# The first pair of heads' matrices loaded and multiplied at the start of the kernel

## What was changed

The matrices of heads 0 and 1 are loaded by GpSimd ahead of its first in_w slice, no longer after all x tiles are normalised. Their 17 product steps and the evictions of these move into the head order of each engine. Their rows lie in bufB rows 12 to 14 and in pool3, not in pool2, where the x tiles land; the normalised tiles move to rows 8 to 11, the spilled router weights `cb9` from pool3 to pool2. Unit 2 of the head (whose PSUM bank the products use) waits for the last product, head 0's `w` for the last unit's eviction (in the place of the first product), and the first eviction into row 12 for the outputs of heads 0 and 1. The second stage starts at slot -12, not -22.

```diff
+FIRST_PAIR = (
+    ("pm", 0, 0), ("pm", 0, 1), ("pa", 0), ("pm", 0, 2), ("pb", 0, 0), ("pm", 0, 3), ("pc", 0),
+    ("pm", 0, 4), ("pb", 0, 1), ("pm", 0, 5), ("pd", 0), ("pm", 0, 6), ("pm", 0, 7), ("pm", 0, 8),
+    ("pm", 0, 9), ("pe", 0, 0), ("pe", 0, 1),
+)
+
+
+def first_needs(st):
+
+    if st[0] == "pm":
+        return [("pm", 0, st[2] - 1)] if st[2] else []
+    return {"pa": [("pm", 0, 0)], "pb": [("pa", 0)], "pc": [("pa", 0), ("pm", 0, 1)],
+            "pd": [("pc", 0), ("pm", 0, 2)], "pe": [("pc", 0), ("pm", 0, 9)]}[st[0]]
...
+    add(("mats", 0), "g", 7.0, [])
+    for n, st in enumerate(FIRST_PAIR):
+        deps = [("mats", 0)] if n == 0 else []
+        if n >= 2:
+            deps.append(("pev",) + FIRST_PAIR[n - 2])
+        deps += [("pev",) + d for d in first_needs(st)]
+        add(st, "p", 0.3, deps)
+        add(("pev",) + st, "v" if st[0] in ("pa", "pb", "pe") else "a", 0.7, [st])
+    for m in range(8):
+        for g in range(4):
+            dep[("unit", m, g)].append(("pev",) + FIRST_PAIR[-1])
+    free = {"dma": 2.0, "p": 0.0, "v": 4.0, "a": 0.0, "g": 2.0}
...
-    slots = {k: [0.0, []] for k in range(-22, 192)}
+    slots = {k: [0.0, []] for k in range(-12, 192)}
...
-    for i in range(8):
+    for i in range(1, 8):
         b = 12 * (2 * i - 3)
-        put(b - 11 if i > 1 else -22, 0.0, "mats", i)
-        lv = [b + 3 + 2 * l for l in range(10)] if i else [-22 + l for l in range(10)]
+        put(b - 11 if i > 1 else -12, 0.0, "mats", i)
+        lv = [b + 3 + 2 * l for l in range(10)]
         for l in range(10):
             put(lv[l], 0.24, "pm", i, l)
-        ex = [b + 6, b + 8, b + 8, b + 10, b + 12, b + 14, b + 16] if i else [
-            -20, -18, -17, -19, -16, -15, -14]
+        ex = [b + 6, b + 8, b + 8, b + 10, b + 12, b + 14, b + 16]
...
-    cb9 = pool3[0:9, :].bitcast(BF16)
+    cb9 = pool2[0:9, 0:2048]
...
-    for st in SSM:
+    for st in list(FIRST_PAIR) + SSM:
...
-        return bufB[:, (11 + t % 4) * D:(12 + t % 4) * D]
+        return bufB[:, (8 + t % 4) * D:(9 + t % 4) * D]
...
+        if h < 2:
+            c = 12 * D + h * 3072 + b * 128
+            return bufB[:, c:c + n * 128]
...
+        if h < 2:
+            c = 512 + h * 640 + b * 128
+            return pool3[:, :].bitcast(BF16)[:, c:c + n * 128]
...
+        if h < 2:
+            return blk(h, 20, 4)
...
+        def load_mats(i):
+
+            e.dma_start(out=blocks(i, 0, [[1, 640]]),
+                        in_=d_mats[:, 2 * i:2 * i + 2, 0:5].rearrange(
+                            "p a b c -> p a (b c)")).then_inc(s[f"mt{i % 2}"], 16)
+            e.dma_start(out=cpair(i, 0), in_=d_mats[:, 2 * i:2 * i + 2, 5]
+                        ).then_inc(s[f"mt{i % 2}"], 16)
+
+        load_mats(0)
...
-                if i == 0:
+                if i == 1:
                     e.wait_ge(s["a_norm"], NT)
                     e.wait_ge(s["v_st"], 5 * NT)
+                if i == 2:
+                    e.wait_ge(s["cbs"], 16)
...
-                    if i == 0:
-                        e.wait_ge(s["a_u"], 32)
...
+        for st in HEAD:
+            if st in o_pp:
+                products(st)
...
+                if n_u == 2:
+                    prepared(("pe", 0, 1))
...
+                if h == 0:
+                    e.wait_ge(s["a_u"], 32)
...
-            if st[0] == "st":
+            if st[0] == "pev":
+                products(st[1:])
+            elif st[0] == "st":
...
+                if (m, g) == (12, 0):
+                    e.wait_ge(s["p_y"], 8)
```

More of the change, by code:

```diff
@@ L100, in head_order @@
             add(("uev", m, g), "a", 0.8, [("unit", m, g), ("ub", m)], 3)
-    free = {"dma": 2.0, "p": 0.0, "v": 4.0, "a": 0.0}
+    add(("mats", 0), "g", 7.0, [])
[10 more added lines that the diff above has]
+    free = {"dma": 2.0, "p": 0.0, "v": 4.0, "a": 0.0, "g": 2.0}
     ready, end, out = {}, {}, []
@@ L469, in xpair, with blocks @@
         x, xt = xn(l)
-        c = (2 * i % 4) * 3072
         if l == 9:
-            return bass.AP(pool2, c + xt * 128, [[16384, 128], [3072, 2], [1, 128]])
-        return bass.AP(pool2, c + xt * 128,
-                       [[16384, 128], [3072, 2], [(x - xt) * 128, 2], [1, 128]])
+            return blocks(i, xt, [[1, 128]])
+        return blocks(i, xt, [[(x - xt) * 128, 2], [1, 128]])
+    def blocks(i, b, inner):
+        if i == 0:
+            return bass.AP(bufB, 12 * D + b * 128, [[NT * D, 128], [3072, 2]] + inner)
+        return bass.AP(pool2, (2 * i % 4) * 3072 + b * 128, [[16384, 128], [3072, 2]] + inner)
     def bpair(i, b):
-        return bass.AP(pool2, (2 * i % 4) * 3072 + b * 128, [[16384, 128], [3072, 2], [1, 128]])
+        return blocks(i, b, [[1, 128]])
     def cpair(i, b, n=1):
+        if i == 0:
+            return pool3[:, :].bitcast(BF16)[:, 512:1792].rearrange(
+                "p (a c) -> p a c", a=2)[:, :, b * 128:(b + n) * 128]
         return bass.AP(pool2, 12288 + (2 * i % 6) * 640 + b * 128,
@@ L781, in gpsimd @@
                     e.wait_ge(s["p_y"], 4 * (2 * i - 5) + 4)
[L782 to L787, removed]
+                load_mats(i)
             elif st[0] == "wload":
@@ L855, in pre @@
             i.then_inc(s["p_pre"], 1)
[L857 to L907, removed]
         def prepared(st):
@@ L911, in prepared, with products @@
             e.wait_ge(s["a_pp"], a_pp[st])
[L913 to L919, removed]
+        def products(st):
+            i, n = st[1], o_pp[st]
+            ps = ppps(n)
+            pair = (2 * i, 2 * i + 1)
+            if n >= 2:
+                prepared(PP[n - 2])
             if st[0] == "pm":
@@ L971, in tensor @@
                          ).then_inc(s["p_pp"], 1)
+        n_u = 0
+        for st in HEAD:
+            if st in o_pp:
+                products(st)
+            elif st[0] == "tr":
+                t = st[1]
+                if t == 0:
+                    e.wait_ge(s["g_ident"], 2)
+                e.wait_ge(s["a_norm"], t + 1)
+                for b in range(2):
+                    if t > 0:
+                        e.wait_ge(s["v_tr" if b else "a_tr"], t)
+                    for kk in range(8):
+                        k = b * 8 + kk
+                        i = e.transpose(trps(b)[:, kk * 128:(kk + 1) * 128],
+                                        xntile(t)[:, k * 128:(k + 1) * 128], ident_b[:, :])
+                    i.then_inc(s["p_tr"], 1)
+            elif st[0] == "rtm":
+                t = st[1]
+                e.wait_ge(s["a_tr"], t + 1)
+                e.wait_ge(s["v_tr"], t + 1)
+                if t == 0:
+                    e.wait_ge(s["cg"], 32)
+                for k in range(NT):
+                    i = e.matmul(rtps(t), A(k, t * 128, t * 128 + 128),
+                                 rwb[:, k * 8:(k + 1) * 8], start=(k == 0), stop=(k == NT - 1))
+                i.then_inc(s["p_rt"], 1)
+            elif st[0] == "pre":
+                pre(st[1])
+            elif st[0] == "cbt":
+                r = st[1]
+                if r == 0:
+                    e.wait_ge(s["v_ctmb"], 1)
+                else:
+                    e.wait_ge(s["v_cb8"], r)
+                for t in range(4):
+                    i = e.matmul(pt[1][0:9, 1024 + t * 128:1152 + t * 128],
+                                 ctmb[:, (4 * r + t) * 9:(4 * r + t) * 9 + 9], ident_b[:, :],
+                                 start=True, stop=True)
+                i.then_inc(s["p_cbt"], 1)
+            elif st[0] == "unit":
+                m, g = st[1:]
+                e.wait_ge(s["v_pr"], m + 1)
+                e.wait_ge(s["a_tr"], 4 * (g + 1))
+                e.wait_ge(s["v_tr"], 4 * (g + 1))
+                if n_u == 2:
+                    prepared(("pe", 0, 1))
+                if n_u >= 4:
+                    e.wait_ge(s["a_u"], n_u - 3)
+                for k in range(NT):
+                    i = e.matmul(ups(n_u), wsl(m)[:, k * 128:(k + 1) * 128],
+                                 A(k, g * SEG, (g + 1) * SEG),
+                                 start=(k == 0), stop=(k == NT - 1))
+                i.then_inc(s["p_u"], 1)
+                n_u += 1
@@ L972, in tensor @@
+        for st in SSM:
+            if st in o_pp:
+                products(st)
             elif st[0] == "w":
@@ L1229, in prep, with products @@
             e.tensor_tensor(wsl(m), rawsl(m), ln1w_full, ALU.mult).then_inc(s["v_pr"], 1)
+        def products(st):
+            i, ps = st[1], ppps(o_pp[st])
+            if st[0] in ("pa", "pb", "pe"):
+                e.wait_ge(s["p_pp"], o_pp[st] + 1)
+            if st[0] == "pa":
+                e.tensor_copy(bpair(i, 6), ps[:, 0:256]).then_inc(s["v_pp"], 1)
+                e.tensor_copy(cpair(i, 1), ps[:, 256:512]).then_inc(s["v_pp"], 1)
+            elif st[0] == "pb":
+                e.tensor_copy(blk(2 * i + st[2], 17, 3), ps[:, 0:384]).then_inc(s["v_pp"], 1)
+            elif st[0] == "pe":
+                e.tensor_copy(kb(2 * i + st[2]), ps).then_inc(s["v_pp"], 1)
```

(19 more changed lines are left out.)

## The computation

```python
def _layernorm(x, axis=-1, eps=1e-5): ...              # no weights
xn = _layernorm(x)                                     # x: (8, 2048, 2048) f32
h = layernorm_w(xn, ln1_w, ln1_b) @ in_w + in_b        # 2048x2048, then 16 heads of 128
# per head, over the 2048 tokens:
#   s = A s + Bm u_t ;  y_t = Cm s + Dm u_t            # A, Bm, Cm, Dm: 128x128
a = xn + (y @ out_w + out_b)
m = layernorm_w(a, ln2_w, ln2_b)
attn = a + gelu(m @ w1 + b1) @ w2 + b2                 # hidden 8192
# 8 experts of rank 128, top 2, on xn normalised row by row:
w = softmax(xn/|xn| @ router_w), top 2 rescaled
ffn = sum_e w_e * (xn @ Wa[e] @ Wb[e])
out = x + attn + ffn
```

## The kernel as it stood

| | |
|---|---|
| median of 3 runs | 2432.65 us |
| profiled execution, its span (slowest core, 3) | 2426.8 us |
| spans of all cores | 2421.2 to 2426.8 us |
| PE busy | 2380.4 us, 98% |
| DVE, ACT, POOL busy | 1315.9, 549.3, 198.5 us |
| chain of waits that ended last | PE 96%, DMA 2% |

### One profiled run, no edit

One profiled execution on the slowest core, in us unless ns is written; L12 is line 12 of the kernel. 1 busy time (PEld: TensorE's weight loads), 2 busy tenths in 40 slices (PEclk: granted clock), 3 DMA queues, 4 the chain that ended last, 5 costly groups with the idle time before them and its releaser, 6 DMA issues.

```text
span 2426.8 us, 35174 instructions; the slowest of 8 cores (2421.2 to 2426.8 us)
## 1 busy us (share of the span) xinstructions
PE 2380.4 (98%) x12280; PEld 1121.3 (46%) x12280; DVE 1315.9 (54%) x2097; ACT 549.3 (23%) x783; POOL 198.5 (8%) x344
## 2 busy tenths in 40 slices
PE   5999999999999999999999999999999999999998
PEld 3545555544444444444444444444444444444444
DVE  6502334436567845655655555575665555565566
ACT  4523332201114332023013013103202302301300
POOL 0000000000000100000000000000000000010100
PEclk9999999999999999999999999999999999999999
DMA  8602224352223654554554554768864544554587
GB/s 221 151 9 44 32 38 80 74 146 41 35 44 75 149 102 87 89 88 87 89 88 86 90 88 87 159 144 196 189 135 87 88 87 87 87 87 87 87 190 210
DMA packets 118618, 245.19 MB, mean 101 GB/s; under 512 B 12841, under 2 KB 55849, under 8 KB 115890
## 3 DMA queue, kind: packets, MB, share of 16 engines
q0 software_dynamic: 61472, 162.59, 39.5%
q1 hardware_dynamic: 56978, 80.35, 10.9%
HBM read 376.07 MB, written 29.40 MB: 167 GB/s over the span
## 4 chain that ended last, share of the span: by engine, by line
PE 96%; DMA 2%; ACT 0%; issue 0%; DVE 0%; DVEq 0%; POOL 0%; ACTq 0%; SPq 0%; POOLq 0%
PE pt_a L1200 50%; PE pt_b L1200 13%; PE pt_a L903 5%; PE pt_b L1048 5%; PE pt_b L1064 5%; PE pt_a L1064 5%; PE pt_b L1033 5%; PE pt_a L1087 2%; PE pt_b L1087 2%; PE pt_a L1019 1%; DMA pool<-x 1%; DMA bufA<-w_p 1%; PE pt_b L980 1%; PE pt_b L1127 1%; PE pt_a L1021 1%
## 5 line engine op out<-in xcount | busy, mean ns | idle before, releaser
L1500 DVE TENSOR_TENSOR bufA<-pt_a,bufA 128x512 bf16<-128x512 f32 (+1 forms) x480 | 331.7, 691 | 439.3 <-PE pt_a L1200 436.2
L1200 PE MATMUL pt_a<-bufB,pool 128*128 128x512 bf16 x2248 | 507.2, 379 | 0.1
L1200 PE MATMUL pt_a<-pool 128*128 128x512 bf16 x1536 | 347.7, 379 | 0.5 <-DVE bufA L1500 0.5
L1200 PEld LDWEIGHTS pt_a<-bufB,pool 128*128 128x128 bf16 x2248 | 219.4, 98 | 262.9 <-issue 0.5
L1692 ACT ACTIVATE bufA<-pt_a 128x512 f32<-128x512 f32 x160 | 95.5, 597 | 819.9 <-PE pt_a L1200 819.9
L1200 PE MATMUL pt_a<-bufB,bufA 128*128 128x512 bf16 x1080 | 245.7, 379 | 0.0
L1200 PEld LDWEIGHTS pt_a<-pool 128*128 128x128 bf16 x1536 | 149.5, 98 | 178.0 <-issue 1.0
L1695 ACT ACTIVATE pool<-bufA,b_c 128x512 bf16<-128x512 f32 x192 | 138.5, 722 | 310.7 <-DVE bufA L1500 310.7
L1500 DVE TENSOR_TENSOR bufA<-pt_b,bufA 128x512 bf16<-128x512 f32 (+1 forms) x160 | 110.6, 692 | 150.1 <-PE pt_b L1200 150.0
L1200 PE MATMUL pt_a<-pool,bufA 128*128 128x512 bf16 x768 | 173.6, 379 | 0.0
L829 POOL DMA_DIRECT2D pool<-w_p x168 | 89.8, 538 | 931.1 <-PE pt_a L1200 925.6
(11 more groups left out here) (198 smaller groups left out, 2383.6 us busy)
## 6 DMA issues: line engine op xcount, KB each, us to landing
pool<-w_p POOLq DMA_DIRECT2D x172, 512.0 KB, 7.0
bufA<-w_p POOLq DMA_DIRECT2D x84, 512.0 KB, 7.1
pool<-x SPq DMA_DIRECT2D x16, 1024.0 KB, 9.8
pool<-in_w_p POOLq DMA_DIRECT2D x16, 512.0 KB, 7.9
pool<-out_w_p POOLq DMA_DIRECT2D x16, 512.0 KB, 5.6
bufA<-x SPq DMA_DIRECT2D x32, 256.0 KB, 4.8
out<-bufA SPq DMA_DIRECT2D x32, 256.0 KB, 4.6
bufB<-x SPq DMA_DIRECT2D x32, 256.0 KB, 11.8
```

Of the source, the lines that this page charges most:

```text
L1200: i = e.matmul(bank(u, x), wblk(u, b)[:, k * 128:(k + 1) * 128], X_(name, k) if up else H_(name, k), start=(k == 0 and j in (0, 1, 3)), st ...
L1500: e.tensor_tensor(out, bank(u, x), other, ALU.add).then_inc(s["v_rd"], 1)
```

## A guess before measuring

The prediction took TensorE to bound the kernel: 9 us of products removed, less 3 us lost in the head, gave 6 us off the 2430.5 us of the runs before, so 2425 us, range 2417 to 2434 us.

## On the chip

About level: a run takes 0.21% more time than it did.

The changed kernel takes 2435.87 us (median of 17 runs) against 2431.3 us for the kernel before beside it (17 runs). The ratio is 1.0021, with a 95% interval of 1.0013 to 1.0030: about 5 us slower, where 6 us faster was forecast. The medians leave no disturbed run out, the ratios do.

The account below looks back on a forecast made before the run.

Parts of the forecast that it names:

- TensorE bounds the kernel from 80 us on: Whole kernel after the first 80 us: TensorE, busy 98% of the span, sets the time.
- what the head loses arrives at the end: From 80 us on: what is taken from TensorE is taken from the kernel's end.
- moving the first two heads' products would save 9 us: Stretch behind the head: 38 matmuls in the powers, 6.2 us, and 18 in other steps, 3 us, are removed.
- 0.163 us for a matmul of 128 columns: Stretch behind the head: price of each removed matmul, from 4.9 us for 30.
- the saving would stay saved: Behind the head: the 9 us counted in full; the 1 us eviction wait only moves to head 0's first step.
- the head would lose 3 us: Head: later x and in_w, and evictions ahead of norms and copies, cost 3 us of the saving.
- 2.6 us: Head: 0.39 MB of early load makes x and in_w come about 2.6 us later.
- 3.7 us to spare: Head, from 40 us on: TensorE has only 3.7 us idle, so later x costs a part of its delay.
- The named way to a slower kernel: Head: late matrices hold up norms, x buffers free 10 us or more late, TensorE starves at 40 to 80 us; about 2437 us.

## Afterwards

### Why the prediction was wrong

**That TensorE bounds the kernel from 80 us on, and that what the head loses arrives at the end, was right.** The part behind the output projection's start is 1910.0 us before and 1910.2 us after, so all that changes ahead of it reaches the end.

**That moving the first two heads' products would save 9 us was the first step to fail, and the larger one: the stage they left got 1.2 us shorter.** Its first part is the price. The prediction took 0.163 us for a matmul of 128 columns, from the busy time of rows of such matmuls, and so 9 us for the 56 matmuls of these products (pair 0). Busy time counts a matmul to its recorded end, 219 ns from its start in these rows, when the next has long started. From start to start of the weight loads the 56 matmuls take 4.7 us, 0.085 us each. Leaving them out of the kernel before, with nothing reordered, shortened the second stage (from the last unit, that is the last of the 32 projections of 16 matmuls in the head, to the output projection) by the same 4.7 us, from 339.4 to 334.7 us, and the kernel by 0.18%. The Trainium skill (TensorE: Matmul & The Clock Gate, "Back-to-back issue gap") gives about 81 ns for one matmul of 128 columns in a stream of weight load and matmul. The trace agrees for pair 0, at 85 ns; averaged over the products of all pairs it has 73 ns, a little less.

**That the saving would stay saved failed too.** The prediction had nothing for the filling matmuls, those of later projections that are laid between the steps of the recurrence. The change spreads them over 204 slots instead of 214. In their new places they wait longer for PSUM banks to be evicted: 8.4 us instead of 5.9 us, averaged over the cores. The stage got 1.2 us shorter, not 4.7. With the filling order of before put back under the change the waits were 6.5 us and the stage took 335.5 us instead of 338.2, 3.9 us less than before. This is seen in the profiled execution; the timed ratio, 1.0021, is the same with and without. About 1 us of the 3.5 us is in no wait that was found.

**That the head would lose 3 us failed as well.** It loses 7.4 us (last unit at 181.7 instead of 174.3 us), in two parts.

- The early load costs 4.8 us by itself. With the load moved (and the normalised tiles in their new rows) and the products left where they were, the kernel took 1.0015 times the time of before and the last unit came at 179.1 us. The prediction put 2.6 us on it, from the queue's average price, and let only a part count, since TensorE had 3.7 us to spare from 40 us on. Neither holds: the load falls on the third and fourth x tiles (21.8 and 26.7 us instead of 17.4 and 22.6), each later load is issued when an earlier one has landed or its buffer is read, and the last tile is still 4.0 us late. A second load of the same size moved the last unit by only 0.1 us in the profiled execution, and the timed spans by about 2 us, so what the cost goes with stays open.
- The rest, 2.6 us, is what comes on top when the products move too, and the gate on the units makes it. All units wait for the end of a chain of 17 product steps, each with an eviction behind it, and the first starts at 49.3 instead of 34.1 us. With two PSUM banks left to the first units so that they need not wait, the last unit came 3.8 us earlier, at 177.9 us, and the kernel was as fast as before (ratio 1.0003). Without the gate the products in the head cost nothing that shows: 177.9 us is 1.2 us less than with the early load alone, little more than the scatter of one execution (two kernels with the same head differ by 0.7 us).

**The named way to a slower kernel, the first norms held up behind the products' evictions until x comes 10 us or more late, began and went no further.** The first norm starts at 18.7 instead of 12.3 us, but the last x tile lands at 98.3 us, 4.7 us later than before and 0.7 us later than with the early load alone, where the first norm started at 12.5 us. With the head order worked out for the measured landing the first norm was back at 12.8 us, and the kernel took 2438.93 us, 0.32% above before, because the chain and the first unit came later still (53.5 us).

**The main cause** of the measured outcome, a slower kernel, is the head: 4.8 us from the early load, which holds up the x tiles, and 2.6 us from the gate on the units, against 1.2 us gained behind it. The larger miss of the prediction is the saving, 7.8 us too high (4.3 us by the price, 3.5 us by what the new filling order took back), against 4.4 us on the head. With the forecast loss of 3 us and the measured gain of 1.2 us the kernel would already have been slower. With the forecast saving of 9 us and the measured loss it would have been faster, so the head alone did not turn the sign; the saving alone would have.

### What to carry to other kernels

An engine that idles for want of input has no free time for work that needs input too: ask what the moved load delays, and for how long that delay can be followed before anything makes it up. Price a removed matmul by the distance between the starts of just those matmuls, not by its busy time and not by a total over two kernels in which others moved too, and when a removal changes a spreading rule, read the waits at the new places as well. Before a chain of small dependent steps is moved into a gap, see which resource it holds to its end (here two PSUM banks): a gate on that resource can cost more than the steps.

### What the runs showed of the hardware

The granted clock between 40 and 60 us (as a share of 2.4 GHz; in a mean below 1.00 a part of the window ran at 1.2 GHz) fell to between 0.67 and 0.74 on seven of eight cores of the changed kernel, where it had been 0.92 to 1.00, after a stretch in which TensorE had mostly small products and waits (13.46 us busy of 20, 192 matmuls). The busy time of that stretch does not tell the kernels apart: before it was 11.18 to 14.68 us, and with the early load alone 7.99 to 10.43 us, after which all eight cores kept 1.00. The clock was 0.91 to 1.00 with the first units freed. It is not needed for the loss: core 0 of the changed kernel kept 1.00 in that window, and its last unit was the latest of all, 185.0 us. What it adds on the other cores is not told apart.

Two loads of GpSimd, 0.39 MB in SBUF, issued at 2.7 and 3.4 us beside the first x tiles, landed at 14.3 and 17.4 us on average, 12 and 14 us after their issue. The same two loads late in the head of the kernel before (issued near 107 us) took about 5 us. The head order had counted on a landing at 9 us.
